# A selective-scan kernel: five of 32 products with B in six chunks made by TensorE on diagonals of B

## The chip, the cores and the metric

The kernel runs on one core of a Trainium2 chip. Its time is the device time of one execution in microseconds (us); the kernel before takes 2156.02 us (median of three runs, 2155.97 to 2161.7). The engines are called TensorE (PE in the rows, PEld its weight loads), VectorE (DVE), ScalarE (ACT), GpSimd (POOL) and SyncE (SP, which issues every DMA).

## The reference, cut to what matters

Four layers follow one another on x of 2 x 1024 x 256: a Mamba block, a bidirectional state-space block, and two attention layers. The change lies in the second layer, whose core is this scan (512 channels e, 16 states n):

```python
def _ssm(u, Wdbc, Wdt, bdt, Alog, Dp):
    dbc = jnp.einsum('bse,re->bsr', u, Wdbc)
    dlt, Bm, Cm = jnp.split(dbc, [R, R + N], axis=-1)
    delta = jax.nn.softplus(jnp.einsum('bsr,er->bse', dlt, Wdt) + bdt)
    A = -jnp.exp(Alog)
    dA = jnp.exp(delta[..., None] * A)
    dBu = delta[..., None] * Bm[:, :, None, :] * u[..., None]
    def step(h, xs):
        dA_t, dBu_t, C_t = xs
        h = dA_t * h + dBu_t
        y = jnp.einsum('ben,bn->be', h, C_t)
        return (h, y)
    ...
    return ys.swapaxes(0, 1) + u * Dp
```

`_ssm` runs once forward and once on the reversed sequence, for each of two batches. The product `delta * u * B` (below: the product with B) is what the change moves to another engine, for some of the states.

## The kernel before

**Chunks and slots.** The two scan layers are cut into 12 chunks of 512 tokens (`WORK`): 0 to 3 belong to the Mamba layer, 4 to 11 to the bidirectional one (4, 5 forward and 6, 7 backward for batch 0; 8, 9 and 10, 11 for batch 1). The second chunk of each direction starts from the states that the first saved (`hlast`). A chunk has 32 slots (`HALVES`): slot h handles state `h % 16` for two blocks of 128 channels at once (blocks 0 and 1 in slots 0 to 15, blocks 2 and 3 in slots 16 to 31). Every block is 128 channels on the partitions by 512 tokens.

**One slot.** For slot `at`, six steps follow one another:

- TensorE spreads one row of B over the 128 partitions of a PSUM bank (`spread`, line 1568; banks 2 and 3 in turn).
- VectorE multiplies it by `w = delta * u` for both blocks into `hbuf`, a ring of five buffers (`load`, line 2134).
- ScalarE makes the two decays `exp(delta * A)` (`decays`, line 1941) in PSUM banks 6 and 7.
- VectorE scans, one block at a time, in place in `hbuf` (`scan`, line 2149).
- GpSimd multiplies the states by C, which a DMA has broadcast from `scr_c` into `cbuf` (line 1336; three buffers, `load_c`, line 1090).
- TensorE adds the result to the sum over states in banks 0 and 1 (`add_state`, line 1589), which frees the buffer of the ring.

**What sets the order.** Each engine runs its own program, written out in the order in which it executes; there is no scheduler. VectorE issues `load(at + 1)` and then `scan(at)`; TensorE issues `spread(at + 2)`, then `add_state(at - 2)`. Other work of the next and the previous chunk is put beside the slots by generators (`beside`), which yield the slot number after which their next step is issued. So TensorE in chunks 5, 6, 9 and 10 makes the z products of the next chunk (`from_x`, line 1423) at slots 4, 6, 8 and 10, in chunks 7 and 8 the out projection (`project_out`, line 1399) at slots 3 to 7, and everywhere the u products at slots 17 to 20 and the `xp` and `dt` products at 21 to 25. GpSimd makes blocks 2 and 3 of `w` at slots 4 to 7 (lines 1248 and 1254), scales the out weights (`w_gated`, line 1185) in chunks 5 and 9 at slot 8, splits B in three parts at 23 and 24 and makes blocks 0 and 1 of the next `w` after slot 27. Small groups of TensorE share PSUM banks 4 and 5 in turn: a group waits until ScalarE has taken the group two before it (`begin`).

## Time and profile before

| | |
|---|---|
| median of the runs | 2156.02 us |
| the profiled execution | 2155.53 us, of which its span is 2153.8 us |
| VectorE busy | 1858.6 us (86% of the span) |
| TensorE busy | 1732.6 us (80%), mean granted clock 0.848 |
| GpSimd busy | 1150.5 us (53%) |
| ScalarE busy | 1197.0 us (56%) |
| DMA engines | 23.8% of their time |

Times in the rows are us from the start of the span unless marked ns. The busy shares are means over stages that differ: the scans of the 12 chunks fill the time from about 88 to 1493 us, the attention layers the rest.
### The profile page before, as it was taken

What the parts mean: (1) busy time and instruction counts of PE and PEld (TensorE: products, weight loads), DVE (VectorE), ACT (ScalarE), POOL (GpSimd) and SP (SyncE); (2) the same over time, 40 slices, a digit from 0 to 9 for tenths busy, and PEclk for the clock granted to TensorE, in tenths of its full rate; (3) what the DMA queues carried; (4) which work ended last, traced back from release to release, by engine and by line L of the source; (5) the groups of instructions that cost most, each with busy time, mean ns of one, the idle gap of its engine ahead of it and who ended that gap; (6) DMA issues with size and microseconds to landing.
All of it is one profiled execution on the core that took longest, in us unless ns stands there. A gap on an engine that the chain in (4) does not pass through costs nothing.

```text
span 2153.8 us, 22529 instructions
## 1 busy us (share of the span) xinstructions
PE 1732.6 (80%) x7648; PEld 590.7 (27%) x7648; DVE 1858.6 (86%) x2189; ACT 1197.0 (56%) x2143; POOL 1150.5 (53%) x584
## 2 busy tenths in 40 slices
PE   6586988769798777878787878787896899999986
PEld 2121322223142111222221212232663333333323
DVE  2688999899999999999999999999566888888803
ACT  2646565554556656546556665654452266666672
POOL 2467878777889877878888787775000000000000
PEclk9698998968888778878777878797998799999998
DMA  5142222222222222222222222322051432220001
GB/s 195 36 145 66 73 76 75 63 70 69 75 69 77 79 72 78 78 70 72 74 77 77 79 75 79 103 71 78 2 107 42 76 47 31 32 32 2 2 2 39
DMA packets 80727, 143.41 MB, mean 67 GB/s; under 512 B 14587, under 2 KB 19643, under 8 KB 80076
## 3 DMA queue, kind: packets, MB, share of 16 engines
q1 hardware_dynamic: 80612, 141.98, 23.8%
q8 instruction: 60, 0.98, 0.2%
q14 instruction: 55, 0.45, 0.1%
HBM read 132.34 MB, written 9.01 MB: 66 GB/s over the span
## 4 chain that ended last, share of the span: by engine, by line
DVE 46%; PE 35%; issue 10%; ACT 5%; POOL 3%; DMA 1%; SPq 1%; DVEq 0%; ACTq 0%; POOLq 0%
DVE hbuf L2149 27%; DVE hbuf L2134 11%; PE psum L684 6%; PE psum L650 5%; PE psum L670 4%; PE psum L1589 4%; PE psum L565 3%; PE psum L1423 2%; DVE gain L965 2%; PE psum L554 2%; POOL hbuf L1336 2%; PE psum L1399 1%; PE psum L1568 1%; PE psum L1450 1%; PE psum L1545 1%
## 5 line engine op out<-in xcount | busy, mean ns | idle before, releaser
L1336 POOL TENSOR_TENSOR hbuf<-hbuf,cbuf 128x1024 f32<-128x1024 f32 x384 | 902.5, 2358 | 292.9 <-DVE hbuf L2149 146.4
L1941 ACT ACTIVATE psum<-slots,cols 128x512 f32<-128x512 f32 x768 | 525.2, 687 | 459.1 <-DVE hbuf L2149 456.4
L1589 PE MATMUL psum<-hbuf,ident 64*64 64x512 f32 x3072 | 524.5, 760 | 212.9 <-POOL hbuf L1336 212.5
L2134 DVE TENSOR_TENSOR hbuf<-slots,psum 128x1024 f32<-128x1024 f32 x384 | 459.2, 1196 | 21.9 <-PE psum L1568 21.8
L2149 DVE TENSOR_TENSOR_SCAN hbuf<-psum,hlast,hbuf 128x512 f32<-128x512 f32 x384 | 470.3, 1265 | 3.1 <-ACT psum L1941 3.1
L2149 DVE TENSOR_TENSOR_SCAN hbuf<-psum,hbuf 128x512 f32<-128x512 f32 x384 | 447.2, 1205 | 3.2 <-ACT psum L1941 3.1
L965 DVE TENSOR_REDUCE gain<-psum 128x1 f32<-128x512 f32 x512 | 315.7, 682 | 59.1 <-PE psum L650 58.8
L516 POOL COPY wl<-hbuf 128x512 f32<-128x512 f32 x8 | 4.9, 616 | 429.2 <-PE psum L684 400.6
L650 PE MATMUL psum<-slots 99*128 99x512 bf16 x512 | 197.1, 400 | 23.9 <-DVE gain L965 11.5
L1568 PE MATMUL psum<-bcs,pick 48*128 48x512 bf16 x384 | 169.9, 443 | 52.6 <-DVE hbuf L2134 50.6
L670 PE MATMUL psum<-slots 102*128 102x512 bf16 x512 | 194.4, 388 | 6.4 <-ACT xn_flat L848 1.7
L1589 PEld LDWEIGHTS psum<-hbuf,ident 64*64 64x64 f32 x3072 | 94.1, 153 | 365.3 <-POOL hbuf L1336 305.4
L848 ACT ACTIVATE slots<-psum 128x512 f32<-128x512 f32 x256 | 133.9, 623 | 62.4 <-PE psum L670 62.4
L1568 PEld LDWEIGHTS psum<-bcs,pick 48*128 48x128 bf16 x384 | 36.7, 96 | 383.9 <-DVE hbuf L2134 231.2
L848 ACT ACTIVATE xn_flat<-psum 128x512 f32<-128x512 f32 x128 | 70.3, 606 | 81.2 <-PE psum L670 81.2
L1423 PE MATMUL psum<-slots,wl 128*128 128x512 f32 x192 | 107.1, 692 | 0.0
L670 PEld LDWEIGHTS psum<-slots 102*128 102x128 bf16 x512 | 49.4, 98 | 141.1 <-issue 50.3
L650 PEld LDWEIGHTS psum<-slots 99*128 99x128 bf16 x512 | 51.3, 100 | 86.0 <-DVE gain L965 45.9
L1949 ACT ACTIVATE hlast<-hbuf 128x2 f32<-128x2 f32 x192 | 39.4, 205 | 63.0 <-DVE hbuf L2149 62.4
L684 PE MATMUL psum<-slots,wl 128*32 128x512 f32 x512 | 67.8, 651 | 7.5 <-issue 7.5
L1399 PE MATMUL psum<-w_gated,slots 128*128 128x256 f32 x256 | 68.3, 415 | 6.1 <-DVE slots L2157 6.1
L848 ACT ACTIVATE wl<-psum 128x512 f32<-128x512 f32 x128 | 70.8, 622 | 3.7 <-PE psum L670 3.5
(263 smaller groups left out, 1962.2 us busy)
## 6 DMA issues: line engine op xcount, KB each, us to landing
cbuf<-scr_c SPq DMA_DIRECT2D x384, 256.0 KB, 3.1
slots<-scr_qk SPq DMA_DIRECT2D x96, 128.0 KB
scr_qk<-slots SPq DMA_DIRECT2D x8, 512.0 KB, 2.8
wl<-in_w SPq DMA_DIRECT2D x1, 3968.0 KB, 12.7
wl<-in_ada_w SPq DMA_DIRECT2D x1, 3584.0 KB
xt<-in_x SPq DMA_DIRECT2D x2, 1024.0 KB, 12.7
wl<-in_w SPq DMA_DIRECT2D x2, 1024.0 KB, 6.4
out<-xt SPq DMA_DIRECT2D x2, 1024.0 KB, 4.7
```

The source lines that it names most:

```text
L650: pe.matmul(psum[:, 4 + n % 4, :], st[0:K_MAX, 0, h, i * P:(i + 1) * P], st[0:K_MAX, 1, h, side * 512:side * 512 + 512], start=True, stop= ...
L670: pe.matmul(psum[:, 1 + n % 3, :], st[0:K_EXP, 1, h, i * P:(i + 1) * P], st[0:K_EXP, 0, h, a * 512:a * 512 + 512], start=True, stop=True). ...
L684: last = pe.matmul(psum[h * 32:h * 32 + 32, 0, :], v_quad[job % 2][:, ip * 2 + il, h, :], probs[g % 2][h][:, il * 512:il * 512 + 512], sta ...
L848: act.activation(probs[g % 2][h][:, il * 512:il * 512 + 512], psum[:, 1 + n % 3, :], ACT.Exp).then_inc(exped, 1)
L965: dve.tensor_reduce(half_max[:, n % 2, at:at + 1], psum[:, 4 + n % 4, :], AX.X, ALU.max).then_inc(maxed, 1)
L1336: pool.tensor_tensor(hs, hs, cbuf[:, at % CRING:at % CRING + 1, :].to_broadcast([P, 2, TC]), ALU.mult).then_inc(weighed, 1)
L1423: last = pe.matmul(ps, w[:, m, at:at + P], src[:, m, :], start=m == 0, stop=m == KD - 1)
L1568: pe.matmul(psum[:, 2 + at % 2, :], pick[:, n:n + 1].to_broadcast([3 * NS, P]), bcs[0:3 * NS, k % 2 * TC:(k % 2 + 1) * TC], start=True, st ...
L1589: last = pe.matmul(psum[side, bank, :], ident[rows_of, rows_of], hbuf[rows_of, at % RING, q, :], start=False, stop=n == NS - 1, skip_group ...
L1941: act.activation(decay_bank(at, q), dts[k % 2][:, e, :], ACT.Exp, scale=coefficient(WORK[k], e, n)).then_inc(decay, 1)
L2134: dve.tensor_tensor(hbuf[:, at % RING, :, :], ws[k % 2][:, 2 * p:2 * p + 2, :], psum[:, 2 + at % 2:3 + at % 2, :].to_broadcast([P, 2, TC]) ...
L2149: dve.tensor_tensor_scan(hs, decay_bank(at, q)[:, way], hs, hlast[:, e, n:n + 1] if c.second else 0.0, ALU.mult, ALU.add).then_inc(scanned, 1)
```

## The change

In chunks 5 to 10, five of the 32 products with B are made by TensorE: in slots 9, 11, 13, 27 and 29 (states 9, 11 and 13 for blocks 0 and 1, states 11 and 13 for blocks 2 and 3). For that, TensorE transposes `w` of the chunk once (`turn_w`, four groups of four transposes), and ScalarE copies the transposes to SBUF (`turned_w`, 24 in all). With `w` transposed as the stationary operand and a 128 x 128 diagonal matrix of B as the moving one, a product of 128 channels by 128 tokens is one matmul; a block of 512 tokens is four (`product(at, q)`, which this text calls a half product), two blocks are eight. The result stands in a PSUM bank, from which the scan reads it, while the decays of these slots go into the ring buffer instead of banks 6 and 7.

The diagonals come through DRAM. `scr_diag` is cleared once (in chunk 1, slot 8, 2304 pieces of 684 bytes); before each of the six chunks the 512 values of each of three states are stored on a diagonal of it (one DMA of 512 four-byte elements after slots 27, 29 and 31 of the chunk before), and the three 128 x 512 matrices are loaded at slot 3. The split of B no longer overwrites its source (`b_left`). Thirty `load` instructions of VectorE and thirty `spread` of TensorE fall away.

```diff
+PE_CHUNKS = range(5, NK - 1)
+PE_STATES = (9, 11, 13)
+PE_SLOTS = (9, 11, 13, 27, 29)
+
+def by_matmul(at):
+    k, h = divmod(at, HALVES)
+    return k in PE_CHUNKS and h in PE_SLOTS
...
+            def store_diagonals(k):
+                for i, n in enumerate(PE_STATES):
+                    yield 27 + 2 * i
...
+                    sp.dma_start(on_diagonal, values, allow_slow_non_contiguous=True).then_inc(diag_stored, 16)
+
+            def load_diagonals(k):
+                nth = k - PE_CHUNKS[0]
+                sp.wait_ge(diag_stored, 16 * len(PE_STATES) * (nth + 1))
+                if nth:
+                    sp.wait_ge(dbu_matmul, 2 * multiplied(k * HALVES - 1))
+                else:
+                    sp.wait_ge(grouped, done("fold", 1, KD))
+                for i in range(len(PE_STATES)):
+                    src = scr_diag[k % 2, i, 0:P * TC].rearrange("(t m) -> t m", m=TC)
+                    sp.dma_start(diag_b[i], src).then_inc(ld_diag[i], 16)
...
+                if j == 1:
+                    yield 8
...
+                    sp.dma_start(everything, src).then_inc(diag_cleared, 16)
...
-                if at >= 2:
-                    pe.wait_ge(dbu, at - 1)
+                before = max((m for m in range(at % 2, at, 2) if not by_matmul(m)), default=None)
+                if by_matmul(at - 2):
+                    pe.wait_ge(scanned, 2 * (at - 2) + 1)
+                elif at >= 2:
+                    pe.wait_ge(dbu, loaded(before))
...
+            def product(at, q):
...
+                pe.wait_ge(taken_act, taken(G["wT", k, 2 * p + q]))
+                pe.wait_ge(ld_diag[i], 16 * (k - PE_CHUNKS[0] + 1))
+                if q:
+                    pe.wait_ge(scanned, 2 * (at - 1) + 2)
+                else:
+                    before = max(m for m in range(at % 2, at, 2) if not by_matmul(m))
+                    pe.wait_ge(dbu, loaded(before))
+                    if by_matmul(at - 2):
+                        pe.wait_ge(scanned, 2 * (at - 2) + 1)
+                for j in range(TB):
+                    last = pe.matmul(product_bank(at, q)[:, j * P:(j + 1) * P], wT[:, j, q * P:(q + 1) * P], diag_b[i][:, j * P:(j + 1) * P],
+                                     start=True, stop=True)
+                last.then_inc(dbu_matmul, 1)
...
-                    if at + 2 < TOTAL:
+                    if by_matmul(at - 1) and not by_matmul(at + 1):
+                        spread(at + 1)
+                    if by_matmul(at):
+                        product(at, 1)
+                    elif at + 2 < TOTAL and not by_matmul(at + 2):
                         spread(at + 2)
                     if at >= 2:
                         add_state(at - 2)
+                    if by_matmul(at + 1):
+                        product(at + 1, 0)
                     side.up_to(h)
...
+                elif by_matmul(at):
+                    act.wait_ge(summed, at - RING + 1)
...
-                    if at + 1 < TOTAL:
+                    if at + 1 < TOTAL and not by_matmul(at + 1):
                         load(at + 1)
```

**TensorE, chunk 5, from slot 7 on, before.** `ident` marks `add_state`, `pick` a `spread`, `slots,wl` a z product; a row counts program instructions.

```order
L1589 MATMUL psum<-hbuf,ident 64x512 x4
L1568 MATMUL psum<-bcs,pick 128x512
L1589 MATMUL psum<-hbuf,ident 64x512 x4
L1423 MATMUL psum<-slots,wl 128x512 x2
L1568 MATMUL psum<-bcs,pick 128x512
L1589 MATMUL psum<-hbuf,ident 64x512 x4
L1568 MATMUL psum<-bcs,pick 128x512
L1589 MATMUL psum<-hbuf,ident 64x512 x4
L1423 MATMUL psum<-slots,wl 128x512 x2
L1568 MATMUL psum<-bcs,pick 128x512
```

The same place of the changed kernel, whose half products are the rows `psum<-wl 128x128`:

```order
L1706 MATMUL psum<-hbuf,ident 64x512 x4
L1658 MATMUL psum<-bcs,pick 128x512
L1706 MATMUL psum<-hbuf,ident 64x512 x4
L1684 MATMUL psum<-wl 128x128 x4
L1498 MATMUL psum<-slots,wl 128x512 x2
L1684 MATMUL psum<-wl 128x128 x4
L1706 MATMUL psum<-hbuf,ident 64x512 x4
L1658 MATMUL psum<-bcs,pick 128x512
L1706 MATMUL psum<-hbuf,ident 64x512 x4
L1684 MATMUL psum<-wl 128x128 x4
L1498 MATMUL psum<-slots,wl 128x512 x2
L1684 MATMUL psum<-wl 128x128 x4
```

The first half product of slots 9 and 11 now stands ahead of the z products of slots 8 and 10, the second one behind them.

**VectorE, chunk 5, around slots 8 to 11, before.** `TENSOR_TENSOR` is `load`, the other rows are the two scans of a slot.

```order
L2134 TENSOR_TENSOR hbuf<-slots,psum 128x1024
L2149 SCALAR_TENSOR_TENSOR hbuf<-psum,hlast,hbuf 128x512 x2
L2134 TENSOR_TENSOR hbuf<-slots,psum 128x1024
L2149 SCALAR_TENSOR_TENSOR hbuf<-psum,hlast,hbuf 128x512 x2
L2134 TENSOR_TENSOR hbuf<-slots,psum 128x1024
L2149 SCALAR_TENSOR_TENSOR hbuf<-psum,hlast,hbuf 128x512 x2
```

And in the changed kernel:

```order
L2278 TENSOR_TENSOR hbuf<-slots,psum 128x1024
L2297 SCALAR_TENSOR_TENSOR hbuf<-psum,hlast,hbuf 128x512 x4
L2278 TENSOR_TENSOR hbuf<-slots,psum 128x1024
L2297 SCALAR_TENSOR_TENSOR hbuf<-hbuf,hlast,psum 128x512 x2
L2297 SCALAR_TENSOR_TENSOR hbuf<-psum,hlast,hbuf 128x512 x2
```

The `load` ahead of the scans of slot 8 and of slot 10 is gone, and the scans of slot 9 read their decays from the ring and their inputs from PSUM, where they read them the other way round.

## Rows read from the trace of the kernel before

**Rows 1.** Part 1 of the page, busy us (share) x instructions:

```profile
PE 1732.6 (80%) x7648; PEld 590.7 (27%) x7648; DVE 1858.6 (86%) x2189; ACT 1197.0 (56%) x2143; POOL 1150.5 (53%) x584
```

**Rows 2.** Busy time by stretch: chunks 5 to 10, and all behind chunk 11:

```profile
core 0: us, PE busy (x) PEld busy (x) DVE busy (x) ACT busy (x) POOL busy (x), PEclk, DMA share, GB/s
697.20:1373.70 676.50, 522.79 (x2188) 134.17 (x2184) 675.31 (x625) 400.11 (x694) 549.82 (x265) 0.78 0.25 76
1493.00:2153.00 660.00, 566.10 (x2840) 246.00 (x2840) 457.73 (x832) 351.22 (x662) 10.84 (x14) 0.92 0.20 34
```

**Rows 3.** Who waited for whom, chunks 5 to 10 (total us, times, longest):

```profile
DVE hbuf L2134 <- PE psum L1568: 0.2, 1, 0.2
DVE hbuf L2149 <- ACT psum L1941: 0.2, 1, 0.2
POOL hbuf L1336 <- DMA cbuf<-scr_c: 1.1, 1, 1.1
```

**Rows 4.** VectorE in order of time, chunk 5 (start, us, engine, line, operation):

```profile
704.03 1.20 DVE L2134 TENSOR_TENSOR hbuf<-slots,psum 128x1024 f32<-128x1024 f32 x1
705.14 2.45 DVE L2149 TENSOR_TENSOR_SCAN hbuf<-psum,hlast,hbuf 128x512 f32<-128x512 f32 x2
707.51 1.20 DVE L2134 TENSOR_TENSOR hbuf<-slots,psum 128x1024 f32<-128x1024 f32 x1
```

**Rows 5.** TensorE in order of time at about 523 us, eight 128 x 128 records:

```profile
523.03 1.97 PE L1413 MATMUL psum<-ident,xn_flat 128*128 128x128 f32 x8
```

**Rows 6.** TensorE in order of time, chunk 5, slots 7 to 11:

```profile
724.19 1.09 PE L1589 MATMUL psum<-hbuf,ident 64*64 64x512 f32 x8 [1.12 <-POOL hbuf L1336]
725.21 3.66 PE L1423 MATMUL psum<-slots,wl 128*128 128x512 f32 x4
728.80 0.39 PE L1568 MATMUL psum<-bcs,pick 48*128 48x512 bf16 x1
732.28 1.98 PE L1423 MATMUL psum<-slots,wl 128*128 128x512 f32 x4
```

**Rows 7.** GpSimd in order of time, chunk 5, slots 7 to 10:

```profile
725.33 2.35 POOL L1336 TENSOR_TENSOR hbuf<-hbuf,cbuf 128x1024 f32<-128x1024 f32 x1
727.63 1.26 POOL L1254 TENSOR_TENSOR slots<-slots 128x512 f32<-128x512 f32 x1
728.86 2.35 POOL L1336 TENSOR_TENSOR hbuf<-hbuf,cbuf 128x1024 f32<-128x1024 f32 x1
731.17 2.35 POOL L1185 TENSOR_TENSOR w_gated<-wl 128x1024 f32<-128x1024 f32 x1
```

**Rows 8.** Busy time by stretch, slots 8 to 13 of chunks 6, 7, 8, 10:

```profile
835.40:855.60 20.20, 16.53 (x66) 4.00 (x70) 20.20 (x20) 11.82 (x23) 16.30 (x8) 0.75 0.26 78
951.70:975.00 23.30, 14.28 (x58) 2.44 (x54) 23.27 (x30) 10.68 (x18) 20.13 (x10) 0.55 0.24 68
1069.20:1092.30 23.10, 13.04 (x58) 2.33 (x54) 22.53 (x29) 11.24 (x24) 20.39 (x10) 0.59 0.24 68
1291.40:1311.50 20.10, 14.51 (x66) 3.76 (x62) 20.10 (x19) 11.96 (x22) 16.20 (x8) 0.85 0.26 79
```

**Rows 9.** Busy time by stretch, slots 26 to 31 of chunks 5 and 10:

```profile
787.70:808.60 20.90, 12.59 (x49) 2.02 (x45) 20.90 (x19) 11.54 (x18) 18.91 (x11) 0.56 0.24 74
1353.50:1373.70 20.20, 11.95 (x49) 2.24 (x53) 20.20 (x19) 12.50 (x26) 18.95 (x12) 0.58 0.22 68
```

**Rows 10.** TensorE in order of time, chunk 5, slots 28 and 29:

```profile
795.80 0.60 PE L1568 MATMUL psum<-bcs,pick 48*128 48x512 bf16 x1
797.18 1.98 PE L1589 MATMUL psum<-hbuf,ident 64*64 64x512 f32 x8 [0.78 <-POOL hbuf L1336]
```

**Rows 11.** GpSimd in order of time, chunk 5, slots 27 to 29:

```profile
797.08 2.50 POOL L1248 TENSOR_TENSOR slots<-slots 128x512 f32<-128x512 f32 x2
799.53 2.51 POOL L1254 TENSOR_TENSOR slots<-slots 128x512 f32<-128x512 f32 x2
801.97 4.68 POOL L1336 TENSOR_TENSOR hbuf<-hbuf,cbuf 128x1024 f32<-128x1024 f32 x2
```

**Rows 12.** Part 6 of the page, DMA issues: KB each, median us to landing:

```profile
cbuf<-scr_c SPq DMA_DIRECT2D x384, 256.0 KB, 3.1
wl<-in_w SPq DMA_DIRECT2D x1, 3968.0 KB, 12.7
xt<-in_x SPq DMA_DIRECT2D x2, 1024.0 KB, 12.7
out<-xt SPq DMA_DIRECT2D x2, 1024.0 KB, 4.7
f_ada<-scr_ada SPq DMA_DIRECT2D x4, 2.0 KB, 12.3
ada_cols<-scr_ada SPq DMA_DIRECT2D x2, 2.0 KB, 2.2
```

**Rows 13.** Who waited for whom in chunk 0, 135 to 170 us:

```profile
POOL hbuf L1336 <- DMA cbuf<-scr_c: 9.0, 1, 9.0
DVE hbuf L2134 <- PE psum L1568: 8.3, 1, 8.3
```

More of the change, by code:

```diff
@@ L1491, in beside @@
                         steps_of(j, e)
+                if j in PE_CHUNKS:
+                    for e in range(2):
+                        yield 2 + e
+                        turn_w(j, e)
                 if first:
```

101 lines of the change are left out of this document (88 added, 13 removed).

## The prediction, made before the changed kernel ran

> **What bounds the kernel now.** I read the busy shares first [rows 1]: VectorE leads with 86%, TensorE follows with 80%. Shares over the whole span mix stages, so next comes the busy time of the stretch that the change touches, chunks 5 to 10 [rows 2]: VectorE is busy for 675.31 of 676.50 us. The list of waits there confirms it [rows 3]: VectorE waits 0.2 us for TensorE's spreads and 0.2 us for ScalarE's decays. So in these chunks the time is VectorE's instruction stream, and what is taken out of it is gained, as long as nobody else becomes late. TensorE (522.79 us busy) and GpSimd (549.82) have room on the mean. Behind chunk 11 the attention layers take 660 us [rows 2], which the change leaves alone; a gain in the chunks moves them forward whole.
>
> **What is removed.** In order of time VectorE starts a product with B at 704.03, the scans behind it at 705.14, and the next product at 707.51 [rows 4]. A slot is thus 3.48 us, of which the product is 1.11 (its own length of 1.20 overlaps the scans' start) and the scans 2.37. Thirty products go: 30 x 1.11 = 33.3 us. That is the most the change can give, apart from the 0.09 us of overlap each, which makes 36.0 the upper bound. The scans that read decays from SBUF and inputs from PSUM swap the places of two operands; I take them at their old 2.37 us for two. No row shows this form, but the form of before has one operand in each memory as well.
>
> **What is added on TensorE.** Sixty half products of eight 128 x 128 records. The nearest row has eight such records of transposes in 1.97 us, at the clock's lower level [rows 5]. For the upper level I scale by the z products, four records of which take 3.66 us low and 1.98 high [rows 6], a factor of 0.54: 1.1 us. Bounds: 1.0 (half of 1.97) and 1.97 (no faster than low). The 24 groups of transposes of w are half as long, 0.6 us high. Thirty spreads of 0.39 go. Together 60 x 1.1 + 24 x 0.6 - 30 x 0.39 = 69 us more in a stretch that shrinks to 643 us: TensorE at (523 + 69) / 643 = 92%. That fits on the mean, but each half product has a deadline, so it must be looked at slot by slot.
>
> **The deadlines.** The second half of a product can only start when both scans of the slot before are done (its bank 7 holds their decays), and must be ready 1.11 + 1.16 = 2.27 us later, when VectorE has made the next load and the first scan. At 1.1 us it fits, at 1.97 us it just fits, if TensorE is idle at its start. TensorE executes in order. Set times from 721.5 us (end of slot 6 in chunk 5), with the shortened slot 8: slot 7 ends at 3.5, slot 8 at 5.85.
>
> - Slots 8 and 9: the summing of slot 6 ends at 3.8 [rows 6], the first half product at 4.9, then the z product: 6.9 at the upper level, 8.6 at the lower (before, it ran low here, 3.66 us). The second half ends at 8.0 high and 10.5 low; it is needed at 5.85 + 2.27 = 8.1. Loss 0 or 2.4 us.
> - Slots 10 and 11: GpSimd works back to back here, it ends the weighing of slot 8 at 9.7 (728.86 + 2.35 in [rows 7]), so the summing of slot 8 ends at 10.8, the first half of 11 at 11.9, z at 13.9, the second half at 15.0. VectorE ends slot 10 at 9.33 + 2.37 = 11.7 and needs it at 14.0. Loss 1.0 us, even at the upper level.
> - Slot 13 has no z product ahead of it and catches up.
>
> So in chunks 5, 6, 9 and 10 I count 1.2 us each for the collision with z, 5 us in all, and for stretches at the lower level (mean clock 0.75 and 0.85 in two of these four [rows 8]) another 1.5 each: 6 us.
>
> Chunks 7 and 8 have no z, but the clock there is 0.55 and 0.59 in slots 8 to 13 [rows 8]. At the lower level two slots cost TensorE 2 x 1.97 for half products, 2 x 1.98 for sums and 0.60 for a spread [rows 10], 8.5 us against 5.85 of VectorE: 2.7 late for each pair, less about 1 of slack, until the clock rises. Before, the clock fell in these stretches when TensorE was little busy (14.28 of 23.30 us even at half speed [rows 8]); with the products it should rise again. 1.5 us each: 3 us. There also the transposes of w at slots 2 and 3 put ScalarE's copy between TensorE and the out projection (the group two before must be taken): 1 us each, 2 us.
>
> Slots 27 to 29 run low in all six chunks (0.56 and 0.58 [rows 9]). The sum before slot 27's second half and the first half of 29 behind it take 0.60 + 2 x 1.98 + 1.97 + 1.97 = 8.5 us at the lower level from the end of slot 26, and the first half of 29 is needed 2.37 + 3.48 + 1.11 = 6.9 us after it: 1.6 late low, nothing late high (0.39 + 2 x 1.09 + 2 x 1.1 = 4.8). I take 0.7 each: 4 us.
>
> **What is added elsewhere.** ScalarE gets 24 copies of about 0.7 us, 17 us beside 400 busy of 676 [rows 2]: hidden, if the decays of the next slot are not behind them. At slot 5 two copies and two other steps precede the decays of slot 6, by about 0.1 us too long; that is inside the rounding. GpSimd does nothing more, but VectorE's shorter slots (2.37) are as short as its weighing (2.35 [rows 7]), so in slots 27 to 30, where it also makes 2.50 + 2.51 us of the next w [rows 11], it falls behind by up to 3 us more. The ring of five buffers covers three slots, about 10 us, so this costs nothing on VectorE.
>
> DMA: 256 KB of C land in 3.1 us [rows 12] and are asked for three slots ahead, 10.4 us less the 2.5 of the weighing: 4.9 us of slack; behind slot 27, with GpSimd back to back (4.68 for two [rows 11]), 1.6. The diagonals' loads are three times that size, 768 KB, at slot 3, where 4.9 cover them. Clearing 1.58 MB: a megabyte in 1024-byte pieces is written in 4.7 us (the store of out in [rows 12]), so about 7 us, 2 more than the slack, and in chunk 1 GpSimd is short of time: 1 us, between 0 and 6. That such a block can hurt shows in chunk 0, where a load of 3968 KB kept GpSimd 9.0 us and VectorE 8.3 us waiting [rows 13]. The 18 stores of 512 four-byte elements: the trace has such elements only as reads, 2.2 us to landing when the queue is empty and 12.3 behind the large load [rows 12]. I take 2.2, nearest in its surroundings, and set them at nothing.
>
> At this place the Trainium skill speaks against the change: DMA: Bandwidth & Descriptors, Specifications, says that below 512 bytes the DMA does a read-modify-write. No row here shows a four-byte write, so by it the price would lie above that of the reads; by how much it does not decide.
>
> **The sum.** -33.3 + 5 + 6 + 3 + 2 + 4 + 1 = -12.3 us. The profiled execution took 2155.5 us (span 2153.8 and 1.7 around it), so 2143.2; the median lies 0.5 above it. Forecast 2144 us.
>
> **The rivals.**
>
> *Nearly all is kept.* The clock follows TensorE's load: with 92% busy it may stay high throughout, as in the attention layers (0.92, [rows 2]). Then only the z collisions, 5 us, and 1 us of clearing remain: 2156 - 27 = 2129. For it: the lower levels stand where TensorE had least to do. Against it: slots 26 to 31 start low.
>
> *A half product is no faster at the upper level.* The bound of 1.97 from rows 5 holds at both: weight loads set the pace, not columns. Then every second half is 0.9 later behind z, twice in four chunks, and the pair of slots takes 2 x 1.97 + 2 x 1.09 + 0.39 = 6.5 us against 5.85: about 2.5 more in each of the four, 1 in each cluster of the rest, some 16 us in all: 2160. Against it: in the rows four z records take 1.98 us high, 0.5 each, hardly above half of 3.66, so their loads are hidden.
> The Trainium skill has this as a rule: TensorE: Matmul & The Clock Gate, Part 3 (Packing small matmuls), says that a weight load overlaps running matmuls only when its row group differs, and these all use the full array. By it the forecast would be this rival's.
>
> *Slower: TensorE stays at the lower level in the clusters.* One cluster of slots 9 to 14 then needs 6 x 1.97 + 6 x 1.98 + 3 x 0.60 + 3.66 = 29 us where VectorE has 17.5, the other about 17 against 11.7. Less 2 us of slack each, some 13 us are lost per chunk against 5.55 gained; from 40% of this on, the change loses. With 60% of it: 0.6 x 13 = 7.8, less 5.55, times 6: +14, 2170. For it: mean clocks of 0.51 to 0.59 there. Against it: TensorE would be wholly busy, and it came back to the upper level before when the u products at slot 17 began.
>
> *Slower: the four-byte stores hold up C.* If each took 8 us in the queue rather than 2, three per chunk would cost about 3 us each behind slot 27: +54 - 12. Nothing in the rows bears it out.
>
> **How the numbers follow.** Forecast, 2137 to 2150: 0.41. Nearly all kept: 0.26. No faster at the upper level, near 2160 or within 6.5 us of 2156: 0.16. Lower level, slower: 0.12. Stores: 0.05. A change can be told from none from 0.3% on, 6.5 us, so faster is below 2149.5 and slower above 2162.5. Faster: 0.41 + 0.26 less 0.02 of the forecast's upper edge = 0.65; within: 0.18; slower: 0.17. The range runs from 2124 (33.3 less 1 of losses) to 2164, which leaves out most of both slower cases; the likeliest case's own is 2137 to 2150.
>
> **What would show it.** In the changed profile: VectorE's products 354 instead of 384 and about 36 us less busy; a slot before 9, 11, 13, 27 or 29 at 2.37 us; VectorE's new waits for the half products at the scans, longest at slots 9 and 11 of chunks 5, 6, 9 and 10, and of 27 and 29; the half product at 1.1 us high and 1.97 low; the mean clock of slots 8 to 13 and 26 to 31 above before. It is wrong if VectorE's idle time in chunks 5 to 10 is far from 20 us, if GpSimd waits for C behind slot 27, or if scans from PSUM inputs take longer than 1.27 us.

## The result, and the profile after

The changed kernel takes 2151.2 us (median of 14 runs, 2147.8 to 2158.0), the kernel before 2156.2 (14 runs, 2154.7 to 2161.7). The ratio is 0.9974, with a 95% interval of 0.9965 to 0.9983. The change gains 5.0 us where 12.3 were forecast. That is less than the 6.5 us that were set as the bound of no change; the time lies inside the predicted range. The profiled execution took 2150.7 us (span 2149.0); before, 2155.5 (span 2153.8).

Busy time of the changed kernel, part 1 of its page, against [rows 1]:

```profile
PE 1756.6 (82%) x8194; PEld 657.3 (31%) x8194; DVE 1828.5 (85%) x2159; ACT 1206.0 (56%) x2167; POOL 1150.2 (54%) x585
```

VectorE lost its thirty products (2189 to 2159 instructions) and 30.1 us of busy time, where the prediction named about 36. The span fell by 4.8. So most of what left VectorE came back as idle time. The windows say where. They show the busy time by stretch, in the columns of [rows 2], for chunks 0 to 4, chunks 5 to 10, and the attention layers behind chunk 11:

```profile
88.58:705.80 617.22, 509.25 (x2068) 159.00 (x2072) 580.78 (x567) 348.80 (x630) 484.25 (x241) 0.83 0.27 78
705.80:1369.70 663.90, 535.19 (x2729) 198.90 (x2721) 644.76 (x594) 409.71 (x718) 548.58 (x264) 0.91 0.28 84
1489.90:2148.50 658.60, 564.49 (x2840) 244.98 (x2840) 457.70 (x831) 351.15 (x662) 10.78 (x14) 0.92 0.20 35
```

and of the kernel before for chunks 0 to 4:

```profile
87.84:697.20 609.36, 496.60 (x2072) 156.06 (x2072) 580.49 (x567) 349.24 (x631) 484.61 (x241) 0.84 0.24 77
```

- Chunks 0 to 4, where no product was moved, take 7.9 us more (617.2 for 609.4). VectorE's work there is the same (580.8 and 580.5).
- Chunks 5 to 10 take 12.6 us less (663.9 for 676.5 in [rows 2]). VectorE, busy for all but 1.2 us of them before, is now idle for 19.1. TensorE's granted clock rose from 0.78 to 0.91.
- Chunk 11 takes 0.8 more, what lies ahead of chunk 0 0.7 more, the rest some 1.6 less.

The sum, 0.7 + 7.9 - 12.6 + 0.8 - 1.6, is the -4.8 of the span.

By chunk, from the ends of the scans in each trace (us; five products are worth 5.65 in a chunk). In what follows the length of a slot is the time from the end of the last scan of the slot before it to the end of its own last scan.

| chunk | 0 | 1 | 2 | 3 | 4 | 5 | 6 | 7 | 8 | 9 | 10 | 11 |
|---|---|---|---|---|---|---|---|---|---|---|---|---|
| before | 131.1 | 118.5 | 120.3 | 124.6 | 114.8 | 111.4 | 108.7 | 121.6 | 114.0 | 111.7 | 109.2 | 119.4 |
| after | 132.3 | 123.0 | 124.1 | 122.6 | 115.3 | 107.0 | 106.8 | 121.1 | 114.1 | 107.6 | 107.2 | 120.2 |

Chunks 5 and 9 keep most of their five products (4.4 and 4.1), 6 and 10 about two fifths (1.9 and 2.0), 7 and 8 next to nothing (0.4 and -0.1). Three things are read below: why chunk 1 grew, what a half product costs, and who is late in chunks 5 to 10. Why chunk 2 grew by 3.8 us and chunk 3 shrank by 2.0 stays open; the experiments narrow it down.

**The clearing.** DMA activity of the changed kernel between 244 and 266 us, the end of the clearing included (busy tenths in 40 slices, then the issues with KB each and median us to landing):

```profile
DMA  3000000368999999999999999999999977975944
DMA packets 2898, 2.64 MB, mean 120 GB/s; under 512 B 80, under 2 KB 2384, under 8 KB 2897
scr_diag<-wl SPq DMA_DIRECT2D x1, 1539.0 KB, 18.5
cbuf<-scr_c SPq DMA_DIRECT2D x4, 256.0 KB, 10.6
```

The same stretch of the kernel before:

```profile
DMA  0000453000043300044300000553000044300003
DMA packets 761, 1.40 MB, mean 63 GB/s; under 512 B 80, under 2 KB 80, under 8 KB 761
```

The one block of 2304 pieces lands 18.5 us after its issue and keeps the DMA engines full for some 13 of them, in which all that they move, the loads of C included, is 138 GB/s. The loads of C behind it land after 10.6 us instead of 3.1 [rows 12]. The waits of the changed kernel in chunk 1 (total us, times, longest) carry that on:

```profile
POOL hbuf L1411 <- DMA cbuf<-scr_c: 6.1, 1, 6.1
DVE hbuf L2278 <- PE psum L1658: 3.8, 1, 3.8
```

GpSimd waits 6.1 us for C, and slot 13 of chunk 1 lasts 7.36 us instead of 3.48. It is the pattern of [rows 13] on a smaller scale.

**The half products.** TensorE of the changed kernel in order of time, chunk 5, slots 9 to 11 (start, us, line, operation, idle time ahead in brackets):

```profile
739.89 1.09 PE L1706 MATMUL psum<-hbuf,ident 64*64 64x512 f32 x8 [0.95 <-POOL hbuf L1411]
740.91 1.16 PE L1684 MATMUL psum<-wl 128*128 128x128 f32 x8
741.91 1.88 PE L1498 MATMUL psum<-slots,wl 128*128 128x512 f32 x4
743.63 1.05 PE L1684 MATMUL psum<-wl 128*128 128x128 f32 x8
```

VectorE at the same time, slots 10 and 11:

```profile
741.72 1.19 DVE L2278 TENSOR_TENSOR hbuf<-slots,psum 128x1024 f32<-128x1024 f32 x1
742.83 1.27 DVE L2297 TENSOR_TENSOR_SCAN hbuf<-hbuf,hlast,psum 128x512 f32<-128x512 f32 x1
744.79 1.28 DVE L2297 TENSOR_TENSOR_SCAN hbuf<-hbuf,hlast,psum 128x512 f32<-128x512 f32 x1 [0.69 <-PE psum L1684]
```

A half product takes 1.05 to 1.16 us, the scan from a PSUM input 1.27, as priced. The z product (`L1498`) stands between the two halves; it ran at the clock's upper level (1.88) and the second scan of slot 11 still had to wait 0.69 us. That is the collision that was worked out, with its place: a sum that waits for GpSimd, the first half, z, the second half.

The longest wait of this kind, 1.91 us in slot 9 of chunk 10, is another matter. There TensorE ran at the lower level, and both rows are long:

```profile
1290.36 1.98 PE L1684 MATMUL psum<-wl 128*128 128x128 f32 x8
1292.13 2.77 PE L1498 MATMUL psum<-slots,wl 128*128 128x512 f32 x4
```

**Who else is late.** In chunk 7, VectorE of the changed kernel:

```profile
963.17 2.44 DVE L2297 TENSOR_TENSOR_SCAN hbuf<-psum,hlast,hbuf 128x512 f32<-128x512 f32 x2
967.73 1.41 DVE L2181 BATCH_NORM_STATS2 stats<-xn_flat 128x6 f32<-128x256 f32 x4 [2.12 <-POOL xn_flat L1291]
```

and GpSimd at that time:

```profile
959.37 1.28 POOL L1328 TENSOR_TENSOR slots<-slots 128x512 f32<-128x512 f32 x1
960.60 2.36 POOL L1289 TENSOR_TENSOR xn_flat<-xn_flat,gain 128x1024 f32<-128x1024 f32 x1
963.03 2.36 POOL L1411 TENSOR_TENSOR hbuf<-hbuf,cbuf 128x1024 f32<-128x1024 f32 x1
965.33 2.36 POOL L1291 TENSOR_TENSOR xn_flat<-xn_flat,shift 128x1024 f32<-128x1024 f32 x1
```

GpSimd works without a gap here. Its normalised row (`xn_flat`) is the input of VectorE's second norm, which stands in slot 11. VectorE has two short slots ahead of it and, counted from the end of slot 5, reaches the norm some 2.2 us earlier than before (16.3 us for 18.5). GpSimd finishes the row 18.4 us after that point in both kernels, so VectorE waits 2.1 us, in chunk 8 2.8. With slot 5 (below) that takes back what the three early products of these chunks save, 3.4 us each.

At the start of chunk 7 GpSimd is also behind. TensorE of the changed kernel, which waits for its weighing:

```profile
917.99 1.99 PE L1706 MATMUL psum<-hbuf,ident 64*64 64x512 f32 x8 [5.56 <-POOL hbuf L1411]
919.91 0.61 PE L1658 MATMUL psum<-bcs,pick 48*128 48x512 bf16 x1
```

And VectorE, which waits for the spread queued behind that sum:

```profile
920.55 1.22 DVE L2278 TENSOR_TENSOR hbuf<-slots,psum 128x1024 f32<-128x1024 f32 x1 [0.95 <-PE psum L1658]
```

The other two places are ScalarE's. In chunk 8 TensorE waits for ScalarE's copy of the transposes before it can begin the out projection, and slot 5 lasts 5.86 instead of 3.43:

```profile
1059.01 3.35 PE L1474 MATMUL psum<-w_gated,slots 128*128 128x256 f32 x8 [2.69 <-ACT wl L1817]
```

And in slot 26 of chunks 6, 8 and 10 the decays come late, behind the last steps of the next chunk's projections (`L1830`, `L1831`). VectorE in chunk 6:

```profile
901.61 2.34 DVE L2297 TENSOR_TENSOR_SCAN hbuf<-psum,hbuf 128x512 f32<-128x512 f32 x2 [0.70 <-ACT psum L2085]
```

The lengths of the slots in chunks 5 to 10, each against its length of before (less 1.13 where the product is gone), give the account of the losses: z collisions 5.9 us (2.0 of it at the lower level, in slot 9 of chunk 10); second norm 4.7; out projection behind the copy 3.3; chunk starts 2.6; slot 26 2.2; single slots elsewhere 2.6. Together 21.3, which with the gain of 12.6 makes 30 x 1.13 = 33.9. The names say what ends the wait there; which of them are causes, the experiments test.

### The profile page after: what moved, and what is told of

The parts are those of the page before. It is cut to its first block, busy times and chain, and to the rows that moved or that the text cites. A ratio compares the mean times of both kernels' runs of the same rounds, so it can differ in the third digit from the quotient of the medians.

```text
span 2149.0 us, 23767 instructions
## 1 busy us (share of the span) xinstructions
PE 1756.6 (82%) x8194; PEld 657.3 (31%) x8194; DVE 1828.5 (85%) x2159; ACT 1206.0 (56%) x2167; POOL 1150.2 (54%) x585
## 4 chain that ended last, share of the span: by engine, by line
PE 40%; DVE 32%; POOL 9%; issue 9%; ACT 6%; DMA 2%; SPq 1%; DVEq 0%; POOLq 0%; ACTq 0%
DVE hbuf L2297 18%; DVE hbuf L2278 7%; POOL hbuf L1411 6%; PE psum L1706 6%; PE psum L726 6%; PE psum L692 5%; PE psum L712 4%; PE psum L1498 3%; PE psum L607 3%; DVE gain L1007 2%; PE psum L596 2%; PE psum L1658 1%; PE psum L1525 1%; DMA cbuf<-scr_c 1%; PE psum L1474 1%
## 5 line engine op out<-in xcount | busy, mean ns | idle before, releaser
L2085 ACT ACTIVATE psum<-slots,cols 128x512 f32<-128x512 f32 x708 | 483.8, 687 | 396.6 <-DVE hbuf L2297 393.8
L1706 PE MATMUL psum<-hbuf,ident 64*64 64x512 f32 x3072 | 488.6, 711 | 177.9 <-POOL hbuf L1411 177.4
L2278 DVE TENSOR_TENSOR hbuf<-slots,psum 128x1024 f32<-128x1024 f32 x354 | 423.4, 1196 | 33.2 <-PE psum L1658 30.0
L2297 DVE TENSOR_TENSOR_SCAN hbuf<-psum,hlast,hbuf 128x512 f32<-128x512 f32 x354 | 432.9, 1265 | 3.9 <-ACT psum L2085 3.9
L2297 DVE TENSOR_TENSOR_SCAN hbuf<-psum,hbuf 128x512 f32<-128x512 f32 x354 | 412.0, 1205 | 6.3 <-ACT psum L2085 6.2
L1658 PE MATMUL psum<-bcs,pick 48*128 48x512 bf16 x354 | 147.1, 421 | 38.4 <-DVE hbuf L2278 37.0
L1498 PE MATMUL psum<-slots,wl 128*128 128x512 f32 x192 | 103.2, 671 | 8.5 <-ACT wl L1817 8.5
L1684 PE MATMUL psum<-wl 128*128 128x128 f32 x480 | 71.9, 299 | 12.0 <-DVE hbuf L2297 8.6
L1684 PEld LDWEIGHTS psum<-wl 128*128 128x128 f32 x480 | 63.5, 206 | 44.5 <-issue 40.0
```

The lines of the kernel that those rows point to most:

```text
L1498: last = pe.matmul(ps, w[:, m, at:at + P], src[:, m, :], start=m == 0, stop=m == KD - 1)
L1658: pe.matmul(psum[:, 2 + at % 2, :], pick[:, n:n + 1].to_broadcast([3 * NS, P]), bcs[0:3 * NS, k % 2 * TC:(k % 2 + 1) * TC], start=True, st ...
L1684: last = pe.matmul(product_bank(at, q)[:, j * P:(j + 1) * P], wT[:, j, q * P:(q + 1) * P], diag_b[i][:, j * P:(j + 1) * P], start=True, st ...
L1706: last = pe.matmul(psum[side, bank, :], ident[rows_of, rows_of], hbuf[rows_of, at % RING, q, :], start=False, stop=n == NS - 1, skip_group ...
L2085: act.activation(decay_bank(at, q), dts[k % 2][:, e, :], ACT.Exp, scale=coefficient(WORK[k], e, n)).then_inc(decay, 1)
L2278: dve.tensor_tensor(hbuf[:, at % RING, :, :], ws[k % 2][:, 2 * p:2 * p + 2, :], psum[:, 2 + at % 2:3 + at % 2, :].to_broadcast([P, 2, TC]) ...
```

## The experiments

### The clearing by itself

Kernel before, with only the scratch block, the clearing of its source and the one DMA:

```diff
+                if j == 1:
+                    yield 8
+                    sp.wait_ge(no_b_ready, 1)
...
+                    sp.dma_start(everything, src).then_inc(diag_cleared, 16)
```

> The kernel before with only the clearing of scr_diag added (its memset and one DMA of 2304 pieces of 684 bytes in chunk 1, slot 8); nothing reads it. Theory: the clearing occupies the DMA engines for about 13 us, C comes late, and GpSimd and with it VectorE wait; it costs 4 to 5 us, nearly half of what chunks 5 to 10 gain: about 2160.5 us, chunk 1 about 4 us longer than 118.5. Rival: chunks 0 to 4 are longer in the changed kernel's profile because the levels of the clock fall otherwise there, a matter of the single execution: then within 1.5 us of the kernel before.

Measured: 2162.8 us against 2156.2, ratio 1.0025 (1.0015 to 1.0036). The medians lie 6.5 us apart; the ratio, which is used here, gives +5.4 us with an interval of 3.2 to 7.8. The block lands after 17.5 us. Chunks 0 and 1 take 132.3 and 122.2 us, 1.2 and 3.7 more; every later chunk is within 0.2 of before. Its waits in chunk 1:

```profile
POOL hbuf L1349 <- DMA cbuf<-scr_c: 5.2, 1, 5.2
DVE hbuf L2147 <- PE psum L1581: 3.3, 1, 3.3
```

The clearing thus costs 5.4 us where the forecast had 1: 4.4 of the 7.3 us between forecast and result, with an interval of 2.2 to 6.8. Two things it does not account for. The 1.2 us in chunk 0 lie ahead of the DMA's issue; they are missing from a trace with the one block (that of "chunks 7 and 8 without their early products") and stand in one with the pieces ("z two slots away"), so they are not the clearing's. And chunk 2 takes 120.1 us here, where the changed kernel has 124.1.

### The clearing in six pieces

The changed kernel, with the same bytes stored by six DMAs of 384 pieces at slots 2, 10 and 18 of chunks 1 and 2:

```diff
-                if j == 1:
-                    yield 8
...
+                if j in (1, 2):
+                    for i in range(3):
+                        yield 2 + 8 * i
...
+                        sp.dma_start(piece, src).then_inc(diag_cleared, 16)
```

> The changed kernel with the clearing cut into six DMAs of 384 pieces (262 KB, the size of one row of C) at slots 2, 10 and 18 of chunks 1 and 2. Theory: each piece takes some 2 us of the DMA engines and fits into the slack of C, so 4 us come back: about 2147 us. Rival (the clearing was not the cost): no change from the changed kernel, 2151 us.

Measured: 2149.7 us, ratio 0.9960 (0.9947 to 0.9974). Each piece lands after 5.0 us (median). In its trace (span 2140.3) there is no wait for C in chunk 1, and the first five chunks are back at 609.5 us, with chunk 5 beginning at 697.5. Its busy time by stretch, chunks 5 to 10:

```profile
697.50:1361.00 663.50, 532.98 (x2729) 198.69 (x2721) 644.62 (x595) 409.67 (x718) 548.56 (x264) 0.91 0.30 84
```

That is 13.0 us below [rows 2]: with the clearing out of the way, the profiled execution, the fastest of its seven, shows the forecast gain (2142.0 us in all, 13.5 below before's). Chunk 2 is back at 120.2 us. The median shows half of the gain, between the 2147 us that were expected and the rival's 2151, and its interval overlaps that of the changed kernel (0.9965 to 0.9983). The seven runs fall into two groups, 2142.1 to 2144.5 (three) and 2149.7 to 2152.7 (four), and the timed runs have no trace. What the upper group may be, is taken up under "the half product first".

### Chunks 7 and 8 without their early products

The changed kernel, where chunks 7 and 8 keep only slots 27 and 29:

```diff
-    return k in PE_CHUNKS and h in PE_SLOTS
+    return k in PE_CHUNKS and h in PE_SLOTS and (k not in (7, 8) or h > NS)
```

> The changed kernel with chunks 7 and 8 making only the products of slots 27 and 29 on TensorE (slots 9, 11 and 13 go back to VectorE). Theory: the early slots gain nothing in these two chunks, since VectorE comes to its second norm 2.3 us before GpSimd has finished x1, and waits; so giving back six products costs less than half of their 6.7 us: 2151 to 2153.5 us. Rival: the wait is only a part, the early slots gain all but it, and without them the time is 2156 us.

Measured: 2150.7 us, ratio 0.9979 (0.9966 to 0.9991), no difference from the changed kernel's 0.9974. Chunk 7 takes 121.9 us (121.1 with them), chunk 8 113.2 (114.1). Six of the thirty products move nothing that the times show, as their waits at the norm and at the out projection had said.

This run also shows what these products do to TensorE's clock. Slots 8 to 13 of chunks 7 and 8 without them:

```profile
954.50:977.80 23.30, 14.99 (x62) 2.48 (x58) 23.27 (x30) 10.69 (x18) 20.14 (x10) 0.56 0.23 69
1070.70:1093.90 23.20, 13.81 (x59) 2.53 (x62) 22.63 (x30) 11.25 (x24) 20.46 (x10) 0.63 0.26 68
```

The granted clock is 0.56 and 0.63, as before the change (0.55 and 0.59 in [rows 8]); with the products it is 0.92 in both.

In this trace and in that of the next run, both with the one block, chunk 2 takes 2.8 and 2.6 us more than before and chunk 3 2.0 less. So the growth of chunk 2 goes with the one block in the changed kernel, and neither with the block alone nor with the pieces. VectorE waits there for spreads, 1.1 and 2.1 us at two places in the changed kernel; what makes them late was not found.

### The second norm later

VectorE's second norm in chunks 7 and 8 from slot 11 to slot 12 (its two steps behind slots 11 and 13 instead of 10 and 12, ScalarE's behind 12 and 14 instead of 11 and 13):

```diff
-                    yield 10
+                    yield 11 if j in (7, 8) else 10
...
-                    yield from measure(k, 1, x1, 12)
+                    yield from measure(k, 1, x1, 13 if j in (7, 8) else 12)
```

> The changed kernel with VectorE's second norm in chunks 7 and 8 one slot later (11 and 13 instead of 10 and 12, ScalarE's steps 12 and 14). Theory: VectorE's wait for GpSimd's x1 (2.1 and 2.8 us) goes: 4 us less than the changed kernel, 2147 us. Rival: what follows (turning the normed tokens, the u products) becomes late instead, and the time stays at 2151 us or rises.

Measured: 2153.0 us, ratio 0.9977 (0.9968 to 0.9986): no gain. Slots 11 and 12 of chunk 7 take 5.88 + 4.05 us where they took 7.60 + 2.35. The wait for GpSimd's row is gone and another stands in its place. TensorE in chunk 7 (the changed kernel has the same 3.04 us ahead of its sum at 965.44, where the wait at the norm covers it):

```profile
962.54 0.39 PE L1658 MATMUL psum<-bcs,pick 48*128 48x512 bf16 x1
965.97 1.25 PE L1706 MATMUL psum<-hbuf,ident 64*64 64x512 f32 x8 [3.04 <-POOL hbuf L1411]
967.14 3.48 PE L1684 MATMUL psum<-wl 128*128 128x128 f32 x16
```

The half product needs nothing from GpSimd, but the sum queued ahead of it does, so TensorE stands idle for 3.04 us with the half product behind. The row `x16` is two half products in one go as soon as the sum is through. VectorE's waits for half products, over chunks 5 to 10, grew from 5.3 us to 12.5:

```profile
DVE hbuf L2297 <- PE psum L1684: 12.5, 11, 2.4
```

So GpSimd holds these slots by two ways, its row and its weighing, and clearing the first alone gives nothing. The second is the next experiment.

### The half product first

The clearing in six pieces, and the first half product of a slot ahead of the sum that waits for GpSimd:

```diff
+                    if by_matmul(at + 1):
+                        product(at + 1, 0)
                     if at >= 2:
                         add_state(at - 2)
-                    if by_matmul(at + 1):
-                        product(at + 1, 0)
                     side.up_to(h)
```

> The changed kernel with the clearing in six pieces, and on TensorE the first half product of a slot issued ahead of the summing of the slot three before, not behind it. Theory: in chunks 7 and 8 the wait of VectorE in slot 11 (2.4 and 2.3 us) is GpSimd's norm step, which delays the weighing, behind which TensorE's summing and then the half product are queued; ahead of the summing it waits for nobody: about 4.5 us less than with the pieces alone (2149.7), 2145 us, and slots 11 and 12 of chunk 7 together 2.4 us shorter. Rival: VectorE waits for x1 itself, as the profile's releaser says; then slot 11 stays at 7.6 us and the time at 2149 to 2150.

Measured: 2142.4 us against 2157.4 in this comparison (this run and those that follow ran on another chip than the four above, so the ratios are what to compare), ratio 0.9927 (0.9911 to 0.9943), below the 0.9960 (0.9947 to 0.9974) of the six pieces alone; the two intervals just miss each other. TensorE in chunk 5, slots 9 to 11:

```profile
735.35 1.09 PE L1707 MATMUL psum<-hbuf,ident 64*64 64x512 f32 x8 [0.74 <-POOL hbuf L1412]
736.37 0.39 PE L1659 MATMUL psum<-bcs,pick 48*128 48x512 bf16 x1
736.69 1.16 PE L1685 MATMUL psum<-wl 128*128 128x128 f32 x8
737.77 1.09 PE L1707 MATMUL psum<-hbuf,ident 64*64 64x512 f32 x8
738.79 1.16 PE L1685 MATMUL psum<-wl 128*128 128x128 f32 x8
```

Slot 11 of chunks 5 and 9 is down from 4.27 and 4.29 to 3.48, that of chunk 6 from 4.88 to 4.33, slot 9 of chunk 10 from 5.38 to 3.36; slot 11 of chunk 10 went from 3.83 to 4.33. Of the 5.9 us of z collisions 1.9 are left, with every z product where it was. So z alone did not cost the 5.9: it took z and the half product queued behind the sum that waits for GpSimd. (Slot 9 of chunk 10 ran at the upper level this time, its z product in 1.98 us, so what of its 2.0 us the order brought was not shown.) Slot 11 of chunks 7 and 8, at 7.60 and 7.99, did not move at all: the norm's wait, untouched by this edit, still holds it. The 2145 us that were expected rested on that slot, so the slots went as the rival said, and that the time came near the expected one was luck: it came from chunks 5, 6, 9 and 10.

The trace of this kernel (span 2146.2, above its own median) also shows the stall that the two groups above may come from. Slot 2 of chunk 9 lasts 6.99 us and slot 2 of chunk 10 6.76, where the changed kernel's trace has 3.89 and 3.56. ScalarE in order of time at the start of chunk 9:

```profile
1152.09 0.69 ACT L2086 ACTIVATE psum<-slots,cols 128x512 f32<-128x512 f32 x1 [0.48 <-DVE hbuf L2298]
1157.20 1.02 ACT L2099 ACTIVATE slots<-psum 128x1024 f32<-128x1024 f32 x1 [4.42 <-PE psum L1707]
```

TensorE in the same stretch:

```profile
1150.81 1.98 PE L1707 MATMUL psum<-hbuf,ident 64*64 64x512 f32 x8
1154.59 0.63 PE L1659 MATMUL psum<-bcs,pick 48*128 48x512 bf16 x1
1155.15 1.98 PE L1707 MATMUL psum<-hbuf,ident 64*64 64x512 f32 x8
```

TensorE runs at the lower level (1.98 for a sum, 0.63 for a spread), the last sum of the chunk ends at 1157.1, ScalarE keeps it (`L2099`) and has the next decays queued behind. VectorE waits 3.42 us. This stall stands in the traces of six of the eleven experiments, in none of the before, the changed kernel and the other five. So it comes and goes between nearly identical kernels. Each has one trace, so that it also comes and goes between executions of one kernel, and separates the two groups, was not shown.

### z two slots away from the products

The half product first, and z's products one slot later (TensorE 5, 7, 9, 11; ScalarE 6, 8, 10, 12):

```diff
-                            yield 4 + 2 * e
+                            yield 5 + 2 * e
...
-                    yield from z_out(k, 5, 2)
+                    yield from z_out(k, 6, 2)
```

> As the run before, and the z products of chunks 5, 6, 9 and 10 one slot later on TensorE (5, 7, 9, 11) and ScalarE (6, 8, 10, 12), so that none stands between the two halves of a product. Theory of the prediction: the z products cost 0.8, 1.8, 0.8 and 2.5 us in slots 9 and 11 of these chunks in the changed kernel; they go: 4 to 6 us less than the run before, about 2140. Rival: TensorE is simply full there, and the loss moves to slots 10, 12 or 13: no gain.

Measured: 2146.9 us, ratio 0.9951 (0.9939 to 0.9963). Slots 9 and 11 of chunks 5, 6 and 10 are clean (at most 3.48), but slot 13 of chunk 5 now takes 4.81 and that of chunks 6 and 10 4.22, and in chunk 9 slots 9, 11 and 13 all take 4.1. Over slots 8 to 14 of the four chunks the loss is 5.6 us, where the half product first had left 1.9 and the changed kernel has 5.9: the rival was right that the loss moves, and against the run before it is worse. At slot 12 of chunk 5 ScalarE waits 1.57 us for TensorE's z product with the next decays queued behind it, and VectorE waits 0.83 us for the half product that TensorE makes behind z.

### The copies one slot earlier

The kernel of the last experiment, with ScalarE's first two copies of the transposes at slots 3 and 4 instead of 4 and 5:

```diff
                     yield 3
+                    if j in PE_CHUNKS:
+                        turned_w(j, 0)
...
                     if j in PE_CHUNKS:
-                        turned_w(j, 0)
+                        turned_w(j, 1)
                     yield 5
-                    if j in PE_CHUNKS:
-                        turned_w(j, 1)
```

> As the run before, and ScalarE's first two copies of the transposed w one slot earlier (3 and 4). Theory: TensorE waits 2.7 us for the first copy before the out projection of chunks 7 and 8, which costs VectorE 2.4 us at slot 5 of chunk 8 and 0.8 of chunk 7: 2 to 3 us less than the run before. Rival: the earlier copies delay ScalarE's decays of slot 4 in all six chunks, no gain or 1 us more.

Measured: 2146.8 us, ratio 0.9947 (0.9936 to 0.9959), like the one before it. Slot 5 of chunk 8 fell from 4.48 to 3.43, that of chunk 7 from 4.39 to 4.03, and the sum shows none of it: chunk 7 lost 1.4 us at its slots 22 and 24 in this trace.

### A sixth product

That kernel with slot 25 added to the list:

```diff
-PE_SLOTS = (9, 11, 13, 27, 29)
+PE_SLOTS = (9, 11, 13, 25, 27, 29)
```

> As the run before, with slot 25 (state 9 of blocks 2 and 3) as a sixth product on TensorE. Theory: with TensorE at the upper level there and no diagonal more to load, each of the six gives most of its 1.11 us: 4 to 6 us less. Rival: the dt products of slots 24 and 25 and ScalarE's steps there stand in the way, as ScalarE's already cost 0.8 us at slot 26 of chunks 6, 8 and 10: no gain.

Measured: 2142.6 us, ratio 0.9934 (0.9922 to 0.9946). Slot 24 is at 2.23 in chunk 8 and 2.78 in chunk 9, but 3.41 in chunks 5 and 6, where another wait takes the place of the product, and slot 26 of chunk 8 grows to 3.59. Chunk 9 begins without the long stall (4.84 for 6.99), and much of the 4 us comes from there and not from the products. (The intervals of this run and the one before overlap.)

### Both ways of GpSimd cleared

The clearing in six pieces, the half product first, and the second norm later:

> The changed kernel with the clearing in six pieces, the first half product ahead of the summing, and VectorE's second norm in chunks 7 and 8 one slot later: the two edits together of which neither alone shortened slots 11 and 12 of these chunks. Theory: two waits on the same late GpSimd stand one behind the other, VectorE's own for x1 and TensorE's for the weighing, behind which the half product was queued; only without both do slots 11 and 12 of chunk 7 fall from 9.9 to some 7.5 us (and of chunk 8 alike), 4 to 5 us less than with the half product ahead alone: about 2138 us. Rival: GpSimd's lateness finds a third way to VectorE (x1 in slot 12, or the ring), slots 11 and 12 stay at 9.9 together.

Measured: 2144.6 us against 2156.7, ratio 0.9940 (0.9926 to 0.9953). Slots 11 to 14 of chunk 7 take 4.01 + 4.05 + 4.04 + 3.58 = 15.7 us, with the half product first alone 17.1; in chunk 8 16.1 and 17.5. So the two edits together give 1.4 us a chunk, where the norm later alone gave 0.1 and 0.3 over the same slots and the half product first alone nothing. That is 2.8 us in all where 4 to 5 were expected. The median, expected at 2138 us, does not show it, and in it stand the stalls that the traces of both kernels have: slot 2 of chunk 9 at 6.99 us and slot 27 of chunk 8 at 6.46 and 6.50.

### Both, with the copies early

```diff
                     yield 3
+                    if j in PE_CHUNKS:
+                        turned_w(j, 0)
...
                     if j in PE_CHUNKS:
-                        turned_w(j, 0)
+                        turned_w(j, 1)
                     yield 5
-                    if j in PE_CHUNKS:
-                        turned_w(j, 1)
```

> As the run before, and ScalarE's first two copies of the transposed w one slot earlier. Theory: slot 5 of chunk 8 falls back to 3.4 us, of chunk 7 to 4.0: 1 to 3 us less than the run before. Rival: nothing, since the low level of the clock at the chunks' starts decides there.

Measured: 2135.3 us, ratio 0.9902 (0.9889 to 0.9916), four runs within 2134.8 to 2137.2. It is 21.4 us faster than the kernel before; only the next one equals it. The 9.3 us below the run before are far more than the 1 to 3 that the theory gave. Its trace has chunks 5 to 10 at 653.9 us:

```profile
697.00:1350.90 653.90, 534.66 (x2729) 196.15 (x2721) 643.75 (x595) 409.19 (x717) 548.34 (x264) 0.91 0.29 86
```

VectorE is idle for 10.2 us of it instead of 19.1. VectorE in chunk 7, where the norm now stands directly behind the scans of slot 11, without a wait:

```profile
956.60 2.45 DVE L2298 TENSOR_TENSOR_SCAN hbuf<-hbuf,hlast,psum 128x512 f32<-128x512 f32 x2
958.96 1.38 DVE L2182 BATCH_NORM_STATS2 stats<-xn_flat 128x6 f32<-128x256 f32 x4
```

ScalarE at the start of chunk 9, which waits 1.22 us for the last sum rather than 4.42:

```profile
1145.43 1.02 ACT L2099 ACTIVATE slots<-psum 128x1024 f32<-128x1024 f32 x1 [1.22 <-PE psum L1707]
```

Slot 5 of chunk 8 is back at 3.43, and slots 27 of chunk 8 and 2 of chunk 9 at 3.35 and 3.79. The medians of the last two kernels lie 9.3 us apart, their spans 6.8; in the traces slot 5 of chunks 7 and 8 is 2.0 of it and the two stalls 6.4, less 1.6 given back in chunk 11; why an edit at slot 5 removes them was not isolated, and with z later it had not.

### The same with six products

> As the run before, and slot 25 as a sixth product on TensorE. Theory: four of the six give 1 us each (in chunks 6, 7 and 10 ScalarE's steps or the dt products take it back): 3 to 5 us less than the run before. Rival: none of it arrives, as VectorE waits in slots 25 and 26 instead.

Measured: 2135.6 us, ratio 0.9901 (0.9888 to 0.9915), the same as with five. Here too most of what the sixth product saves in slot 24 is not there or comes back in slot 26 (2.23 and 3.59 us in chunk 8, 3.42 and 3.04 in chunk 10).

## Why the prediction was wrong

**The term that failed is the clearing.** It was set at 1 us, from "about 7 us, 2 more than the slack". By itself it cost 5.4 us (3.2 to 7.8). In the profiled execution of the changed kernel chunks 0 to 4, where no other term of the sum stood, take 7.9 more, and all of it is gone with the pieces. The 7 us came from the store of `out`, a megabyte in 4.7 us [rows 12]. That rate did not hold: 1539 KB took 17.5 and 18.5 us to land, and with the DMA engines full they moved 138 GB/s, the loads of C included. The bound of 6 was named, and the value at its low end chosen; the pattern of [rows 13], where a large transfer had held C for 9 us, was the nearer row. Of the 7.3 us by which the forecast missed, this term is 4.4 (2.2 to 6.8) by the experiment; in the profiled execution chunks 0 to 4 are 6.9 of the miss. Shown with its path is the wait for C in chunk 1, 3.7 us by itself and 4.5 in the changed kernel. The 3.8 us of chunk 2, which the clearing alone does not bring, less the 2.0 that chunk 3 gives back, stay open.

The Trainium skill (DMA: Bandwidth & Descriptors, Specifications) gives 512 bytes as the least transfer at line rate. The pieces here have 684, and 1.58 MB in 18.5 us is 85 GB/s, against 1024-byte pieces at 223 ([rows 12]: 1.05 MB in 4.7 us). So the size of a piece above that mark did not secure the rate. The block shared the engines with loads of C, and no run varied the size of a piece alone, so how much of it is the size was not shown.

**The sum within the chunks was right, several of its terms were not.** Losses of 20 us were predicted in chunks 5 to 10 (5 + 6 + 3 + 2 + 4), the trace has 21.3 against the same slots, or 12.6 us gained where 13.3 were forecast. But:

- *Gross saving*, 33.3 us with 36.0 as the bound: 33.9 by the slots. Held.
- *Half product*, 1.1 us at the upper level: 1.05 to 1.16, weight loads beside. Held. The rival "no faster at the upper level" is out. The Trainium skill's rule behind it (TensorE: Matmul & The Clock Gate, Part 3, that a weight load overlaps only for another row group) does not fit here, where all loads go to the full array: eight records with eight loads pass in 1.05 us, and the loads, at a median of 0.19 each, would take 1.5 by themselves, so they overlap.
- *Scans from PSUM inputs* at their old length: 1264 ns both. Held.
- *z collisions*, 5 us in chunks 5, 6, 9 and 10: 3.9 with z at the upper level, at the slots that were named. The worked chain (a sum behind GpSimd, the first half, z, the second half) held: with the half product ahead of the sum most of the loss went.
- *Stretches at the lower level*, 6 + 3 + 4 us: only 2.0 of it came, in slot 9 of chunk 10. The mean clock of chunks 5 to 10 rose from 0.78 to 0.91, and in slots 8 to 13 of chunks 6, 7 and 8 it stood at 1.00, 0.92 and 0.92 where [rows 8] had 0.75, 0.55 and 0.59. These slots in the changed kernel, chunks 6 to 8:

```profile
840.80:859.40 18.60, 17.35 (x112) 8.72 (x108) 17.00 (x16) 11.88 (x23) 16.16 (x8) 1.00 0.29 85
956.80:979.20 22.40, 15.62 (x108) 8.70 (x100) 20.18 (x27) 10.49 (x18) 20.16 (x10) 0.92 0.23 71
1073.50:1096.10 22.60, 15.94 (x108) 8.09 (x108) 19.75 (x27) 11.29 (x24) 20.48 (x10) 0.92 0.25 71
```

  On this point the rival "nearly all is kept" had the mechanism right: with more work TensorE kept its clock, and without the early products it fell to 0.56 and 0.63 in chunks 7 and 8. Its time of 2129 was wrong all the same, since it saw only the z collisions and 1 us of clearing.
- *Transposes and the copy*, 2 us: 3.3, at slot 5 of chunks 7 and 8. The path held, the size was 1.3 short.
- *ScalarE's copies hidden*: mostly, but the shorter slots left ScalarE 2.2 us late at slot 26 of chunks 6, 8 and 10, which was in no term.
- *"This costs nothing on VectorE"*, said of GpSimd's lag: false. It was reasoned from the ring of five buffers. GpSimd reaches VectorE by two other ways: its row feeds the second norm (4.7 us in chunks 7 and 8), and TensorE, in order, has spreads and half products queued behind the sum that waits for the weighing (2.6 us at the starts of chunks 7 and 9, and the wait that took the norm's place when that was moved).
- *Four-byte stores* at nothing: held for VectorE, whose slots 27 to 31 are within 0.2 us of before. But a sign of being wrong that the prediction named did come: GpSimd waits for C behind slot 27, in chunks 6, 7, 8 and 10, 0.9 to 1.0 us each and 3.7 in all, where before it waited so once (1.1 in chunk 10). In chunk 6 the load of C is issued directly behind such a store. That the store delays it was not tested.

So of the 13 us expected from the clock 11 did not come, and 12 us that were in no term were found with GpSimd, ScalarE and single slots. The two stood against each other, and the agreement of the sums is luck. The rivals on the slower side (TensorE at the lower level; stores that hold up C for 8 us) did not come.

## What to carry to other kernels

- Price a bulk transfer by a row of its own piece size or by the worst near row, ask what sits in the same queue behind it, and spread it over the slots where the queue has room. Here it cost 5.4 us by itself, beside the 12.6 that the change gained in its own chunks.
- When an engine's slots shrink, look for every thing that it takes from the others, not only at the buffers between them: inputs of side work (the norm), and instructions queued behind a wait on a third engine. Where two such waits lie at one place, clearing one gives next to nothing; here clearing both gave 1.4 us a chunk.
- Work that is put on TensorE where it was idle may pay for itself in its clock (0.92 with the early products of chunks 7 and 8, 0.56 and 0.63 without). Estimate the level from the load after the change, not from the level before.
